# Cross-attention and routed FFN on one core: where the fourth and the eighth head's scores stand in a step

## What was changed

The matmuls of a head's scores become a function, `scores(at, k)`. In the loop over `k`, head 3 is left out at its old place and head 7 too: head 7 is called directly behind head 6, before T(6); head 3 behind T(2), before the logits, the transpose of Mt and the second value burst. The order of the scores among themselves stays 0 to 7, and each head keeps its bank and its wait. No other engine's stream changes.

```diff
+            def scores(at, k):
+                c = at.mod(4, 2)
+                if k == 0:
+                    v = 32 * ((at.r + 2) // 4 + 1)
+                    wait(pe, s_stk[c], v if at.i is None else 32 * at.i + v)
+                wait(pe, s_red, at.value(8, 16 + k + 1 - S_BACK[at.mod(2)][k]))
+                for t in range(2):
+                    last = nc.tensor.matmul(bank_s[S_BANK[at.mod(2)][k]][:, T * t:T * t + T],
+                                            Q[c][0:KR, ORDER[k], P * t:P * t + P], K[c][0:KR, ORDER[k], :],
+                                            start=True, stop=True)
+                last.then_inc(s_S, 1)
...
                 for k in range(H):
                     if at.has(2):
-                        c = at.mod(4, 2)
-                        if k == 0:
...
-                        last.then_inc(s_S, 1)
+                        for head in {3: (), 6: (6, 7), 7: ()}.get(k, (k,)):
+                            scores(at, head)
...
                         last.then_inc(s_ST, 1)
+                    if k == 2 and at.has(2):
+                        scores(at, 3)
```

## What the kernel has to compute

```python
x = x + xattn(layernorm(x), ctx, Wq, bq, Wk, bk, Wv, bv, Wo, bo)
#   q, k, v = projections, split into 8 heads of 8 channels; rotary embedding on q and k
#   scores = q k^T / sqrt(8);  p = softmax(scores);  out = p v;  projection Wo
x = x + ffn(layernorm(x), Wr, bias, Wg, Wu, Wd, sWg, sWu, sWd)
#   top 2 of softmax(x Wr^T + bias), renormalised; w * (silu(x Wg_e) * (x Wu_e)) Wd_e summed
#   plus the shared silu(x sWg) * (x sWu) sWd
```

## The kernel as it stood

| | |
|---|---|
| median of 3 runs | 729.96 us (729.77 to 733.55) |
| the profiled execution | 730.49 us, span 728.4 us |
| TensorE matmul busy | 686.7 us, 94% of the span |
| VectorE, ScalarE, GpSimd busy | 579.5, 531.3, 471.2 us |

### Profiler output for the unedited kernel

One profiled execution on the slowest core, in us unless ns is written; L12 is line 12 of the kernel. 1 busy time (PEld: TensorE's weight loads), 2 busy tenths in 40 slices (PEclk: granted clock), 3 DMA queues, 4 the chain that ended last, 5 costly groups with the idle time before them and its releaser, 6 DMA issues.

```text
span 728.4 us, 19409 instructions
## 1 busy us (share of the span) xinstructions
PE 686.7 (94%) x5941; PEld 481.4 (66%) x5941; DVE 579.5 (80%) x1535; ACT 531.3 (73%) x1211; POOL 471.2 (65%) x817
## 2 busy tenths in 40 slices
PE   2599999999999999999999999999989999999994
PEld 1356666666666666666666666666568888888883
DVE  6779999899899889889988998998747534466666
ACT  3278898888898898899888889897752355555551
POOL 3666777666777778778777777774355036665653
PEclk9999999999999999999999999999999999999998
DMA  5656544445465455544545544545175445788775
GB/s 159 186 163 199 172 122 120 138 132 152 145 172 169 146 174 151 156 145 129 153 142 152 154 146 126 157 132 158 47 230 194 118 118 165 220 251 285 243 234 166
DMA packets 97146, 118.81 MB, mean 163 GB/s; under 512 B 12820, under 2 KB 81303, under 8 KB 97048
## 3 DMA queue, kind: packets, MB, share of 16 engines
q1 hardware_dynamic: 89684, 100.16, 46.0%
q0 software_dynamic: 6864, 16.93, 6.6%
q10 hardware_dynamic: 500, 0.49, 0.3%
HBM read 76.87 MB, written 42.11 MB: 163 GB/s over the span
## 4 chain that ended last, share of the span: by engine, by line
PE 60%; issue 5%; ACT 3%; POOL 2%; DVE 2%; DMA 2%; ACTq 0%; POOLq 0%; DVEq 0%; SPq 0%
PE bank_o L1386 11%; PE bank_st L1449 9%; PE bank_st L1569 9%; PE bank_s L1412 8%; PE bank_s L1587 4%; PE bank_st L1364 3%; ACT Pr L835 3%; PE bank_b L1430 2%; PE bank_b L1463 2%; PE bank_b L1456 1%; PE bank_s L1371 1%; PE bank_a L1504 1%; PE bank_b L1557 1%; PE bank_a L1557 1%; PE bank_b L1495 1%
## 5 line engine op out<-in xcount | busy, mean ns | idle before, releaser
L1167 DVE TENSOR_REDUCE M<-bank_s 128x2 f32<-128x512 f32 x512 | 339.0, 681 | 48.7 <-PE bank_s L1412 46.5
L835 ACT ACTIVATE Pr<-bank_st 128x512 f32<-128x512 f32 x503 | 291.8, 596 | 39.1 <-PE bank_st L1449 25.6
L1412 PE MATMUL bank_s<-QK 72*128 72x256 bf16 x1024 | 201.3, 280 | 6.2 <-DMA QK<-parts 5.0
L1449 PE MATMUL bank_st<-QK 98*128 98x256 bf16 x1006 | 195.3, 276 | 6.0 <-ACT Pr L835 0.2
L1386 PE MATMUL bank_o<-Pr,wide 128*32 128x256 f32 x2048 | 138.7, 386 | 0.5 <-ACT Pr L835 0.5
L1412 PEld LDWEIGHTS bank_s<-QK 72*128 72x128 bf16 x1024 | 91.9, 99 | 63.0 <-DVE M L1167 29.0
L771 POOL DMA_INDIRECT results<-Pr,ids_out x79 | 78.5, 994 | 78.9 <-issue 41.4
L1449 PEld LDWEIGHTS bank_st<-QK 98*128 98x128 bf16 x1006 | 89.0, 98 | 53.7 <-ACT Pr L835 30.9
L739 POOL TENSOR_TENSOR work<-turned,tab 128x256 f32<-128x256 f32 x62 | 45.6, 736 | 87.9 <-ACT turned L801 87.6
L1569 PE MATMUL bank_st<-QK,xn 128*128 x316 | 82.1, 383 | 0.4 <-issue 0.4
L1386 PEld LDWEIGHTS bank_o<-Pr,wide 128*32 128x32 f32 x2048 | 55.9, 110 | 35.3 <-issue 14.1
(11 more groups left out here) (176 smaller groups left out, 1059.5 us busy)
## 6 DMA issues: line engine op xcount, KB each, us to landing
QK<-parts SPq DMA_DIRECT2D x127, 288.0 KB
parts<-parts_sb SPq DMA_DIRECT2D x64, 192.0 KB, 2.4
wide<-slots SPq DMA_DIRECT2D x79, 130.0 KB, 2.5
ctx_kv<-ctx_dram SPq DMA_DIRECT2D x64, 128.0 KB, 2.6
xT_all<-results SPq DMA_DIRECT2D x14, 512.0 KB, 4.8
QK<-w_gu SPq DMA_DIRECT2D x8, 512.0 KB, 9.1
parts<-parts_sb SPq DMA_DIRECT2D x31, 128.0 KB, 2.9
X<-x_dram SPq DMA_DIRECT2D x7, 512.0 KB, 5.1
```

The source lines that it names most:

```text
L835: nc.scalar.activation(Pr[k][:], bank_of_scores(at.r, k)[:], ACT.Exp, scale=SCALE).then_inc(s_exp, 1)
L1167: nc.vector.tensor_reduce(M[:, c, 2 * ORDER[k]:2 * ORDER[k] + 2], bank_s[S_BANK[c][k]][:].rearrange("p (a s) -> p a s", a=2), AX.X, ALU.ma ...
L1412: last = nc.tensor.matmul(bank_s[S_BANK[at.mod(2)][k]][:, T * t:T * t + T], Q[c][0:KR, ORDER[k], P * t:P * t + P], K[c][0:KR, ORDER[k], :] ...
L1449: last = nc.tensor.matmul(bank_of_scores(at.r, k)[:, T * s:T * s + T], K[c][0:MROW + 2, ORDER[k], P * s:P * s + P], Q[c][0:MROW + 2, ORDER ...
```

## On the chip

The kernel now needs 0.96% less time.

The changed kernel takes 723.34 us, the median of four runs (722.27 to 727.47), against 731.35 for four of the kernel before: a ratio of 0.9904, interval 0.988 to 0.9928. Six more runs of it, in another comparison, gave 725.23 and 0.992 (0.9889 to 0.995). It is faster by 0.5 to 1.2%; the forecast was 725.3.

What follows compares the result with a forecast made beforehand. TensorE, busy 94%, was taken as the bound. Gains of 2.7 (steps 18 to 57), 1.7 (1 to 17) and 0.3 (step 61) sum to 4.7 us: 730.49 to 725.8, 725.3 from the runs' median; range 722 to 726.3.

Steps and rivals of the forecast that it cites:

- S(7) into the hole: Steps 1 to 57: head 7's scores fill the 0.25 us hole before T(6), free to start; 0.22 us a step.
- the bound of 0.1: Sign against the prediction: T(6) starting more than 0.1 us later behind S(6).
- gross 12.5 us: TensorE, 57 steps x 0.22 us from moving S(7), before anything is taken back.
- The ring: Steps 18 to 57: rotary copy, GpSimd's stores, SyncE's Mt transfer, T(0) leave 2.7 us of 8.8 gross.
- rival A: The whole hole before T(6) is won: 12.5 us, giving 717.5; chance 0.10.
- the ring's length: T(0) to the next rotary copy holds S(3), burst and T(3), sum unchanged; 15.55 us per two steps.
- new neighbours: TensorE, burst to T and S to logits or maxima's transpose: -6 to +6 us in all, no change taken.
- Held S(3) in early even steps: Even steps up to 10: S(3) waits some 0.29 us for VectorE's reduction of head 0; five steps, 1.4 us.
- The tail: Step 61: last maxima come 0.3 us earlier, the store, T(0) of step 63 and the rest follow; 0.3 us gained.
- Rival B: VectorE and ScalarE set the pace, so the time stays at 730 within 3.6 us; chance 0.28.
- Rival C: S(3) held in front of the burst delays all behind it on TensorE: 8.7 us slower, 739; chance 0.07.

Runs made afterwards that it cites:

- Mt first: SyncE issues the maxima's transfer before its wait for GpSimd's stores: 721.16 us in the changed kernel, 729.32 in the kernel before, 722.31 with only S(7) moved.
- the second profile: The changed kernel run once more without an edit: median 725.23 us, its profiled execution 725.68 us, span 723.6.
- the kernel at 716.5: Changed kernel with the maxima's transfer issued first and S(3) left behind the burst in even steps up to 10 or with remainder 6 or 0 by 8: 716.50 us.

## Review

### Why the prediction was right, and where not

**S(7) into the hole: right in even steps, half right in odd ones.** T(6) is 0.47 behind S(6) with S(7) between them, and T(7) is directly behind the burst. The two kernels with S(7) alone and the even steps of 7.88 show that it is worth its 0.22 there. But the forecast took S(7) as free to start in every step. In ten of the twenty odd steps of 18 to 57 (21, 23, 29, 31 and so on) it waits 0.12 or 0.13 for VectorE, and T(6) starts 0.57 or 0.58 behind S(6), which is at the bound of 0.1 that the prediction had set. With Mt first on both sides, S(7)'s move takes most odd steps from 7.34 to 7.24 to 7.29 only. So the gross 12.5 us was too high.

**The ring takes time back: right in kind, too large in size.** There are 15 waits of T(0) where 15 or 20 were forecast, and 6.9 us where 7 or more was. With Mt taken out of the ring the waits go and 2.9 to 3.6 us come back. But 2.0 us come back in the kernel before as well, without any move. With Mt first on both sides, steps 18 to 57 gain 6.1 us by both moves (311.21 to 305.08) and 5.7 by S(7) alone (305.48); with Mt behind the stores it is 5.2 (4.5) and 2.6. So the ring takes 1.0 to 1.6 us from the two moves together, and 3.1 from S(7)'s alone; the forecast had let it take 5.7 (0.42 in ten pairs, 0.29 in five). For the same reasons rival A fell: its 12.5 us were not reached even with the ring open. Steps 0 to 57 are 10.2 us shorter than before then, and 8.3 of that is the moves' (453.06 to 444.80). Only with S(3) moved where it is free do the moves reach 12.4 (440.67), and that includes a gain that A did not count, the next step.

**The step that failed: the ring's length.** I wrote that T(0) to the next rotary copy holds S(3), the burst and T(3), "whose sum is unchanged", and took no change for the new neighbours, between bounds of -0.1 and +0.1 us a step. The sum shrank by 0.17 in the 15 even steps in which S(3) isn't held and by nothing in odd ones, near the lower bound on the mean of the two, and the ring went from 15.55 to 15.34. Steps 18 to 57 gained 5.2 us (4.5 in the second profile) where the forecast has 2.7. The kernel with S(3) behind the logits, which has everything but this, gained 3.0 there: with the ring closed, which hides S(7)'s waits in odd steps, the 2.7 was near for what it counted.

I had compared kinds of neighbours by type, and found as many as before. What counted was idle time: the 0.18 us in front of the logits' weight loads, a third kind of hole that the table of waits names and that I had passed over. S(3) stands in it now. Two things could keep the logits back in the kernel before, and they end close together there: ScalarE's copy, which ended at 322.18, 0.06 ahead of the load, and the time that TensorE itself needs for the logits' waits behind a T that had been held. The next part shows that the second is enough by itself. Which of them ends the hole in the kernel before is open; shown is that S(3) in this row fills it, and that one row later it doesn't.

**Held S(3) in early even steps: right in size.** The hold was forecast at 0.29. Step 8 of the kernel after, TensorE's T(2) and S(3):

```profile
101.58 0.39 PE L1454 MATMUL bank_st<-QK 98*128 98x256 bf16 x2
102.12 0.39 PE L1401 MATMUL bank_s<-QK 72*128 72x256 bf16 x2 [0.15 <-DVE M L1167]
```

S(3) is 0.54 behind T(2), 0.31 more than in step 36. Behind a held S(3) the hole in front of the logits is there again, though ScalarE's copy had long ended, at 101.80:

```profile
101.42 0.38 ACT L890 ACTIVATE xT_all<-bank_b 128x256 f32<-128x256 f32 x1
...
102.41 0.30 PEld L1470 LDWEIGHTS bank_b<-wr,xT_all 128*128 128x128 f32 x2 [0.18 <-issue]
```

"issue" is idle time in which the engine waited for nothing that the profile shows. The trace has two of TensorE's semaphore instructions in it (the views leave these out), at 102.23 and 102.34. In step 36 of the same kernel the same two run at 317.17 and 317.28, while S(3)'s weights are loaded, and no idle time is left. So a hold costs its own length and the 0.17 besides. Steps 8 and 10 were 8.20 and 8.19 (8.12 before). The odd steps 5, 7 and 9 gained more than 0.22: 7.53 became 7.20, 7.14 and 7.18. Together steps 0 to 17 gained 2.5 us (2.25 in the second profile); the forecast was 1.7.

**The tail: right for what it named, with losses that it had not.** From T(0) of step 61 to that of step 63 the gain is 0.4 us, as forecast (0.3). But S(0) of step 60 now waits for its QK<-parts, which SyncE issues only when T of step 58 has ended, and steps 58 to 60 took 22.5 us in the second profile against 21.5. Behind T(0) of step 63 the two profiles of the changed kernel took 201.9 and 200.3 us against 199.3 before, though nothing there was changed; over the ten profiles of this case that part takes 199.3 to 203.2, so this difference can't be put down to the change. All in all, by the second profile: 2.25 + 4.48 - 0.49 (steps 58 to 62) - 1.44 (up to step 0 and behind step 63) = 4.8 us, from 728.4 to 723.6. That this equals the forecast's 4.7 is luck. Steps 0 to 57 gained 6.7 us (7.7 in the first profile) where 4.4 was forecast, and losses that I had not seen made up for it in this pair of profiles. By the medians the gain is 8.0 and 6.0 us.

**Rival B (VectorE and ScalarE set the pace): fell.** With 716.5 us the kernel goes 14 us below before, with VectorE and ScalarE doing the same work.

**Rival C (held S(3)): its mechanism was there,** in even steps up to 16 and, by about 0.1 us, in five later ones; once the ring was opened, in ten of 18 to 57 by 0.20 to 0.25. Taking it away in these was worth 4.1 us.

### What to carry to other kernels

A hole in a busy engine's stream is worth what the next binding loop leaves of it: follow the loop round (here rotary copy, stores, SyncE's queue, T(0)) before counting holes, and open it with the same change. Idle time of the weight loads in front of a small matmul is a hole too: an instruction whose operands are there, moved into it, shortens the stream by itself. A move that is repeated in every step should be made only in those steps in which its operand is there.

### What was not expected of the hardware

In the profiled run of the kernel after, TensorE stood idle for 1.2 us while S(0) of step 60 waited, and its granted clock fell soon after. Stretches of that run, columns as in the earlier trace rows:

```profile
499.00:500.20 1.20, 0.21 (x2) 0.00 (x0) 0.34 (x1) 0.60 (x1) 0.43 (x2) 1.00 0.15 45
500.20:502.00 1.80, 1.71 (x14) 1.30 (x15) 1.31 (x4) 1.09 (x3) 0.42 (x1) 1.00 0.53 176
502.00:504.00 2.00, 2.00 (x23) 1.11 (x21) 1.33 (x4) 0.99 (x3) 1.56 (x4) 0.64 0.41 145
504.00:506.00 2.00, 2.00 (x13) 1.32 (x10) 0.61 (x1) 1.16 (x3) 1.06 (x2) 0.51 0.35 125
```

It was still at 1.00 in the first 1.8 us after the idle time, and then at 0.64 and 0.51 of full speed in the next two stretches of 2 us, which is the lower of the two levels (1.2 of 2.4 GHz) for most of them. Step 60 took 8.87 us instead of 7.24. In the second profile the same wait, of 1.09 us, left the clock at 1.00, so this doesn't follow every such idle time:

```profile
501.62 0.39 PE L1401 MATMUL bank_s<-QK 72*128 72x256 bf16 x2 [1.09 <-DMA QK<-parts]
```

This explains 1.6 us of the one long run. The part behind step 63 has such stretches too: in four of the ten profiles (after, S(3) alone, after with Mt first, S(3) behind the logits) the clock is at the lower level in one stretch between 573 and 586 us, soon after an idle time of TensorE of 0.72 us; the six others have the same idle time there and no fall. These four took 201.8 to 203.2 us behind T(0) of step 63, the others 199.3 to 201.2. What makes the runs of this kernel spread over 6 us (722.3 to 728.4) where the kernel at 716.5 spreads over 1.6 was not tried. Nor was why that transfer landed 8.0 us and 7.2 us behind its issue, when before it took no more than 6.7 us.
